# Moving the second batch's gates one chunk earlier in VectorE's order

## The chip, the cores and the metric

The kernel runs on one core of one Trainium2 chip. The metric is the device time of one execution in microseconds (us), the median of the timed runs. One further execution was taken with the hardware profiler; all rows below come from it. The engines are TensorE (PE in the profile, PEld for its weight loads), VectorE (DVE), ScalarE (ACT), GpSimd (POOL) and SyncE (SP, which here only starts transfers).

## The reference

A transformer block for two batches of 2048 tokens, width 256: linear attention with rotary keys and queries, then a feed-forward layer whose expert is chosen per batch. Six modulation vectors per batch come from a small product; the two gates `ga` and `gb` multiply what attention and the feed-forward layer add to `x`.

```python
mod = (_silu(L0_c) @ L0_wmod).reshape(L0_c.shape[0], 6, 1, -1)
sa, ca, ga, sb, cb, gb = (mod[:, 0], mod[:, 1], mod[:, 2], mod[:, 3], mod[:, 4], mod[:, 5])
ga = (2 * (ga >= 0) - 1) * jnp.maximum(jnp.abs(ga), 0.25)
gb = (2 * (gb >= 0) - 1) * jnp.maximum(jnp.abs(gb), 0.25)
h = _layernorm(x, axis=-1) * (1 + ca) + sa
x = x + ga * _L0_attn_ref(h, L0_attn_W_qkv, L0_attn_W_out)
h = _layernorm(x, axis=-1) * (1 + cb) + sb
x = x + gb * _L0_ffn_ref(h, L0_ffn_Wr, L0_ffn_br, L0_ffn_W1, L0_ffn_b1, L0_ffn_W2, L0_ffn_b2)
```

In `_L0_attn_ref`, queries and keys get the rotary embedding and `elu(.) + 1` as feature map; `kv` and `k_sum` are sums over all tokens of a batch, so all keys of a batch must be done before any of its attention outputs.

## The kernel before, in words

Each batch b (0, 1) is worked in NC = 4 chunks c of 512 tokens. Every engine has one written-out instruction list and runs it strictly in order; the engines meet only through semaphores. A call such as `k_feature(0, 1)` below means batch 0, chunk 1. For a chunk of the attention part the work goes through these steps:

- VectorE `norm_stats` (lines 724, 728) takes mean and variance; GpSimd `norm` (364 to 372) makes scale and offset; ScalarE `normalise_first` (528) applies them; TensorE `turn` (1048) transposes; ScalarE `modulate` (540) writes the modulated chunk twice, `hfull` and rounded `hhi`; GpSimd `h_low` (385) writes the remainder `hlo`.
- TensorE `k_product` and `q_product` (1016) multiply these with the weights into PSUM (`psK`, `psQ`).
- Keys: VectorE `k_products` (770, 771) multiplies with cosine and sine, GpSimd `k_rope` (406, 407) adds the halves, ScalarE `k_exp` (570 Exp, 571 ReLU), VectorE `k_feature` (778) joins them to the tile `kf`, TensorE `kth` (1138) accumulates the chunk's keys times its normalised inputs into `psG`. The last chunk's keys go in two halves.
- Queries, the same: VectorE `q_products` (748, 749), GpSimd `q_rope` (390, 391), ScalarE `q_exp` (564, 565), VectorE `q_feature` (754), which comes one chunk later in VectorE's order.

Gates. `gate_parts` (804, 806) makes a sign and a size for both batches, once, before the loop; they lie in `gsgn` and `gmag`, inside the part of `qf` that holds chunk 3's query features later. `gates(b)` joins them for one batch into the tile `gate`: two instructions of 64 partitions x 512 (line 812), as each batch's 64 rows are written to both halves of the partitions. `gates(0)` runs ahead of the loop. The gates of batch 0 are first read by `wout_g` (939), at the end of chunk 1; those of batch 1 by `wout_g` of batch 1 and by the expert weights' scaling.

VectorE's order in batch 0, chunk 1: `k_products`, `q_feature(0, 0)`, `q_products`, `k_feature`, `wout_g`. In chunk 2: `k_products`, `q_feature(0, 1)`, `q_products`, `gates(1)`, `norm_stats(0, 1, 0)` (first layer norm of batch 1, chunk 0), `k_feature`. In chunk 3: `k_products`, `norm_stats(0, 1, 1)`, `mod_columns(1)`, `k_feature`, `q_feature(0, 2)`.

TensorE's order from `q_product(0, 2)` on: `kth(0, 1)`, `mod_columns(1)` (1028), `k_product(0, 3)`, `q_product(0, 3)`, `kth(0, 2)`, `kth(0, 3)`. GpSimd's: `k_rope(0, 1)`, `q_rope(0, 1)`, `h_low(0, 3)`, `k_rope(0, 2)`, `q_rope(0, 2)`, `norm(0, 1, 0)`, `k_rope(0, 3)`. After `kth(0, 3)` follow the attention outputs of batch 0, batch 1's attention, and both batches' feed-forward products.

Of the kernel before, what the change touches and what calls it, by code (L numbers as in the profile page):

```python
# [63 lines left out]
def build(nc, x, wqk, wv, wout, wr, br, w1, b1t, w2, b2, c_t, wmod, eye, ropeq, ropek, mask_kv, mask_h, out):  # L64
    with ExitStack() as ctx:
# [639 lines left out]
        def _(dve):  # L705
# [3 lines left out]
            def mod_columns(n):  # L709

                dve.wait_ge(s_mc_ps, n + 1)
                o = modcol[:, :, 2 * n:2 * n + 2, :].rearrange("p b m k -> p (m k) b")
                ps = modcol_ps(n).rearrange("p (m b) -> p m b", b=B)
                dve.tensor_copy(o[:, 0:KD, :], ps[:, 0:KD, :])
                dve.tensor_scalar(o[:, KD:, :], ps[:, KD:, :], 1.0, None, ALU.add).then_inc(s_modcol, 1)

            def norm_stats(n, b, c):
                i = n * NC + c
                if n == 0:
                    dve.wait_ge(s_x[c], b * 16 + 16)  # L720
                else:
                    dve.wait_ge(s_x2, b * NC + c + 1)
                for r in range(TPC):
                    last = dve.bn_stats(stats[:, i, r, :], xres[:, b, TPC * c + r, :])  # L724
                last.then_inc(s_bn[n], 1)
                dve.wait_ge(s_bn[n], b * NC + c + 1)
                for r in range(TPC):
                    last = dve.bn_aggr(mv[:, i, r, :], stats[:, i, r, :])
                last.then_inc(s_mv[n], 1)
# [21 lines left out]
            def q_feature(b, c):  # L751

                dve.wait_ge(s_qe, 2 * (b * NC + c + 1))
                dve.scalar_tensor_tensor(qf[:, :, toks(c)], uq[:], 1.0, tq[:], ALU.min, ALU.add).then_inc(s_qf, 1)

            def k_products(b, c):
                dve.wait_ge(s_k, b * NC + c + 1)
                dve.wait_ge(s_const[CRK], 16)
                if b >= 1 and c == 0:
                    dve.wait_ge(s_qs, b * NC)  # L760
                if c >= 1:
                    dve.wait_ge(s_kf, b * KP + c)
                ps = psK[:].rearrange("p a (m n) -> p (a m) n", n=D)
                for r in K_PARTS[c]:
                    n = (r.stop - r.start) * 2
                    cos, sin = (rk[:, j, TPC * c + r.start:TPC * c + r.stop, :, :].rearrange("p t a j -> p (t a) j")
                                .unsqueeze(2).to_broadcast([P, n, HEADS, HALF]) for j in range(2))
                    i = ps[:, r, :].rearrange("p t (a h j) -> p (t a) h j", h=HEADS, j=HALF)
                    o = [t[:, r, :, :].rearrange("p t a (h j) -> p (t a) h j", j=HALF) for t in (tk, uk)]
                    dve.tensor_tensor(o[0], i, cos, ALU.mult)  # L770
                    dve.tensor_tensor(o[1], i, sin, ALU.mult).then_inc(s_km, 1)

            def k_feature(b, c):
                if c >= 2:
                    dve.wait_ge(s_G, b * KP + c - 1)
                for i, r in enumerate(K_PARTS[c]):
                    dve.wait_ge(s_ke, 2 * (b * KP + c + i + 1))
                    dve.scalar_tensor_tensor(kf[c % 2][:, r, :], uk[:, r, :, :].rearrange("p t a n -> p t (a n)"), 1.0,  # L778
                                             tk[:, r, :, :].rearrange("p t a n -> p t (a n)"),
                                             ALU.min, ALU.add).then_inc(s_kf, 1)  # L780

            def route_mean(b):

                dve.wait_ge(s_hT[1], b * NC + NC)
                dve.tensor_reduce(hsr[:], hsum[:], AX.X, ALU.add).then_inc(s_hsr, 1)
                dve.wait_ge(s_hsr, 3 * b + 1)
                dve.tensor_scalar(hmean[:], hsr[:], 1.0 / T, None, ALU.mult).then_inc(s_hm, 1)

            def route_index(b):

                dve.wait_ge(s_rt, b + 1)
                dve.wait_ge(s_const[CWR], 32)
                dve.tensor_tensor(score[:], route_ps(b)[0:1, 0, 0:E], br_sb[:], ALU.add).then_inc(s_hsr, 1)
                dve.wait_ge(s_hsr, 3 * b + 2)
                dve.max(top8[:], score[:]).then_inc(s_hsr, 1)
                dve.wait_ge(s_hsr, 3 * b + 3)
                if b >= 1:
                    dve.wait_ge(s_wl[0], 16 * b)
                dve.max_index(topi[:], top8[:], score[:]).then_inc(s_idx, 1)
# [105 lines left out]
            for b in range(B):  # L905

                for c in range(NC):
                    if c == NC - 1 and b >= 1:
                        route_index(b - 1)
                    if (b, c) not in EARLY:  # L910
                        k_products(b, c)
                    if c == NC - 1 and b == 0:
                        norm_stats(0, b + 1, 1)
                        mod_columns(1)
                    if c == NC - 1:
                        k_feature(b, c)
                    if c >= 1:
                        q_feature(b, c - 1)
                    if (b, c) == (B - 1, NC - 1):
                        h2_split(0)  # L920
                    elif c < NC - 1:
                        q_products(b, c)
                    if c == 2 and b == 0:
                        gates(1)
                    if b >= 1 and c == 0:
                        norm_stats(0, b, NC - 1)
                        norm_stats(1, b - 1, NC - 1)
                    if c == 2 and b >= 1:
                        route_mean(b - 1)
                    if c == 2 and b + 1 < B:  # L930
                        norm_stats(0, b + 1, 0)
                    if c < NC - 1:
                        k_feature(b, c)
                    if (b, c) == (0, 0):
                        norm_stats(0, b, NC - 1)
                    if c == 1:
                        dve.wait_ge(s_gates, b + 1)
                        dve.wait_ge(s_const[CWO], 16)
                        dve.tensor_tensor(wout_g[:], wout_sb[:],
                                          gate[:, b, 0, :].unsqueeze(1).to_broadcast([P, KD, D]),  # L940
                                          ALU.mult).then_inc(s_wog, 1)

                dve.wait_ge(s_rowmod, b + 1)
                dve.wait_ge(s_kf, b * KP + KP)
                dve.wait_ge(s_G, b * KP + KP)
                dve.wait_ge(s_ks, b + 1)
                for f in range(2):
                    last = dve.scalar_tensor_tensor(gsc[:, f, :], rowmod[:, b, 1, :], 1.0, psG[:, f, 0:D],
                                                    ALU.add, ALU.mult)
                last.then_inc(s_gsc, 1)  # L950
                dve.wait_ge(s_gsc, b + 1)
                for f in range(2):
                    last = dve.scalar_tensor_tensor(hm[:, f, :], rowmod[:, b, 0, :], ks[:, f:f + 1], gsc[:, f, :],
                                                    ALU.mult, ALU.add)
                last.then_inc(s_Hm, 1)
                den_scale(b, 0)
                q_products(b, NC - 1)

                dve.wait_ge(s_kv, b + 1)
                dve.wait_ge(s_const[CMK], 16)  # L960
                dve.tensor_tensor(kvbd.rearrange("p h f n -> p (h f) n"),
                                  psG[:, 1, 0:2 * P].rearrange("p (a n) -> p a n", n=P // 2),
                                  mkv[:].unsqueeze(1).to_broadcast([P, 2 * KD, P // 2]), ALU.mult).then_inc(s_kvb, 1)
                q_scale(b)
                den_scale(b, 1)

                den_scale(b, 2)
                q_feature(b, NC - 1)

                if b + 1 < B:  # L970
                    den_scale(b, 3)
                    residual(b, 0)
                    norm_stats(1, b, 0)
                    residual(b, 1)
                    norm_stats(1, b, 1)
                    norm_stats(0, b + 1, 2)
                    residual(b, 2)
                    k_products(b + 1, 0)
                    residual(b, 3)
                    norm_stats(1, b, 2)  # L980
# [5 lines left out]
            for t in range(B * NG):  # L986
                b, g, c, f = t // NG, t % NG, t // NF, t % NF
# [380 lines left out]
```

## Time and profile before

| what | value |
|---|---|
| median of 3 runs | 355.87 us (355.86 to 355.99) |
| time of the profiled execution | 356.51 us |
| span of its instructions | 354.7 us |
| mean granted TensorE clock | 0.99 of full speed |
| busy share of the span | PE 94%, PEld 82%, DVE 70%, ACT 45%, POOL 49% |

The span runs from the first to the last instruction of the profiled execution; its time includes what lies around that. A busy share is a mean over stages that are limited by different engines, so a stage has to be read by itself.

### The profile page before, as it was taken

How to read it: one execution, taken by the hardware profiler on the slowest of the kernel's cores; microseconds unless marked ns; L12 is line 12 of the kernel's file. 1: busy time of each engine (PE TensorE's matmuls, PEld its weight loads, DVE VectorE, ACT ScalarE, POOL GpSimd, SP SyncE). 2: the span in 40 equal slices, each digit the busy share in tenths (PEclk: the TensorE clock that was granted, in tenths of full speed). 3: DMA queues.
4: the chain of work that ended last, by engine and by line, in shares of the span. 5: the costliest groups of instructions: out<-in, count | busy, mean ns of one | idle time of the engine just before them, and what ended most of it. 6: DMA issues, size and time to landing. Idle time of an engine off the chain costs nothing.

```text
span 354.7 us, 5538 instructions
## 1 busy us (share of the span) xinstructions
PE 334.5 (94%) x2110; PEld 289.6 (82%) x2110; DVE 248.1 (70%) x410; ACT 161.0 (45%) x280; POOL 175.0 (49%) x180
## 2 busy tenths in 40 slices
PE   8899996999989888989999999999999999999996
PEld 4659795777877776678989899999999999999996
DVE  4576799759576677967899973747978796474442
ACT  1559654573668984145288422233432222222220
POOL 2447888279779575297999500004990740000000
PEclk9699999999999999999999999999999999999999
DMA  8990100000000007000000026100101001010011
GB/s 263 384 342 5 58 2 0 0 2 1 2 1 2 0 2 252 0 3 0 2 0 3 0 91 222 61 0 0 63 0 61 0 3 59 2 59 2 0 59 61
DMA packets 14620, 18.31 MB, mean 52 GB/s; under 512 B 1538, under 2 KB 12674, under 8 KB 14594
## 3 DMA queue, kind: packets, MB, share of 16 engines
q1 hardware_dynamic: 13794, 16.90, 14.2%
q10 hardware_dynamic: 800, 1.05, 0.9%
q8 instruction: 17, 0.28, 0.3%
q14 instruction: 9, 0.07, 0.1%
HBM read 13.76 MB, written 4.19 MB: 51 GB/s over the span
## 4 chain that ended last, share of the span: by engine, by line
PE 57%; DVE 14%; ACT 10%; POOL 7%; issue 7%; DMA 2%; SPq 1%; DVEq 0%; ACTq 0%; POOLq 0%
PE psT L1016 21%; PE psQ L1016 13%; PE psK L1016 11%; PE psQ L1184 3%; DMA rawcat<-wmod 2%; PE psG L1138 2%; PE psG L1184 2%; ACT hhi L540 2%; DVE a L868 2%; ACT hfull L540 2%; DVE stats L724 2%; PE psK L1092 1%; POOL hlo L385 1%; ACT uk L570 1%; POOL qs L400 1%
## 5 line engine op out<-in xcount | busy, mean ns | idle before, releaser
L619 ACT ACTIVATE act<-psT,b1c 128x512 f32<-128x512 f32 x64 | 43.9, 687 | 112.1 <-PE psT L1016 81.5
L868 DVE CAST a_late<-act 128x512 fp32r<-128x512 f32 x32 | 17.1, 535 | 31.9 <-ACT act L619 31.9
L412 POOL TENSOR_TENSOR w1split<-rawcat,w1split 128x256 fp32r<-128x256 f32 x16 | 15.0, 943 | 46.7 <-ACT w1split L603 46.7
L1016 PE MATMUL psT<-h2hi_even,w1split 128*128 128x512 f32 x128 | 35.7, 401 | 1.5 <-DVE h2lo_even L856 1.5
L1016 PE MATMUL psT<-h2hi_odd,w1split 128*128 128x512 f32 x128 | 35.2, 397 | 0.0
L868 DVE CAST a<-act 128x512 fp32r<-128x512 f32 x32 | 22.6, 705 | 18.0 <-ACT act L619 17.9
L1138 PE MATMUL psG<-xhat,kf 128*128 128x257 f32 x128 | 29.6, 383 | 4.4 <-DVE kf L778 3.4
L870 DVE TENSOR_TENSOR a<-act,a 128x512 fp32r<-128x512 f32 x32 | 32.5, 1016 | 1.1
L1138 PEld LDWEIGHTS psG<-xhat,kf 128*128 128x128 f32 x128 | 23.8, 189 | 9.8 <-DVE kf L778 5.2
L870 DVE TENSOR_TENSOR a_late<-act,a_late 128x512 fp32r<-128x512 f32 x32 | 28.6, 895 | 1.1
L1016 PEld LDWEIGHTS psT<-h2hi_even,w1split 128*128 128x128 f32 x128 | 22.1, 190 | 4.8 <-DVE h2lo_even L856 1.9
L724 DVE BATCH_NORM_STATS2 stats<-xres 128x6 f32<-128x256 f32 x64 | 22.3, 411 | 4.6 <-DMA xres<-x 4.4
L431 POOL TENSOR_TENSOR xres<-xres,gb_b 128x1024 f32<-128x1024 f32 x8 | 21.0, 2660 | 8.9 <-DVE gb_b L862 8.9
L1016 PEld LDWEIGHTS psT<-h2hi_odd,w1split 128*128 128x128 f32 x128 | 22.0, 190 | 2.9
L1016 PE MATMUL psK<-w2hi,a 128*128 128x256 f32 x128 | 23.7, 283 | 0.0
L1016 PE MATMUL psK<-w2hi,a_late 128*128 128x256 f32 x128 | 23.6, 282 | 0.0
L1016 PE MATMUL psQ<-w2hi,a_late 128*128 128x256 f32 x128 | 23.6, 282 | 0.0
L1016 PE MATMUL psQ<-w2hi,a 128*128 128x256 f32 x128 | 23.6, 282 | 0.0
L385 POOL TENSOR_TENSOR hlo<-hfull,hhi 128x1024 fp32r<-128x1024 f32 x7 | 16.6, 2369 | 12.2 <-ACT hhi L540 12.2
L1016 PEld LDWEIGHTS psK<-w2hi,a 128*128 128x128 f32 x128 | 20.9, 190 | 1.5 <-issue 0.2
L1016 PEld LDWEIGHTS psK<-w2hi,a_late 128*128 128x128 f32 x128 | 21.0, 191 | 1.3
L1016 PEld LDWEIGHTS psQ<-w2hi,a 128*128 128x128 f32 x128 | 20.9, 191 | 1.2
(163 smaller groups left out, 851.9 us busy)
## 6 DMA issues: line engine op xcount, KB each, us to landing
rawcat<-w SPq DMA_DIRECT2D x4, 1024.0 KB, 6.1
xres<-x SPq DMA_DIRECT2D x7, 512.0 KB, 9.4
out<-xres SPq DMA_DIRECT2D x7, 512.0 KB, 2.9
rq<-ropeq SPq DMA_DIRECT2D x4, 512.0 KB, 10.3
rawcat<-wmod SPq DMA_DIRECT2D x1, 1024.0 KB, 8.5
xres<-x ACTq DMA_DIRECT2D x1, 512.0 KB, 3.7
rawcat<-wmod SPq DMA_DIRECT2D x1, 512.0 KB, 5.7
tq<-wqk ACTq DMA_DIRECT2D x1, 512.0 KB, 6.9
```

The lines of the kernel that those rows point to most:

```text
L385: pool.tensor_tensor(hlo[j][:], hfull[j][:], hhi[j][:].bitcast(F32), ALU.subtract).then_inc(s_hlo, 1)
L400: pool.tensor_tensor(qs[c % 2][:], qf[:, :, toks(c)], rwide[c % 2].unsqueeze(1).to_broadcast([P, 2, CH]), ALU.mult).then_inc(s_qs, 1)
L412: pool.tensor_tensor(w1split[:, f, 1, :, :], w1raw[:, :, at], w1split[:, f, 0, :, :].bitcast(F32), ALU.subtract).then_inc(s_w1, 1)
L431: pool.tensor_tensor(v, v, gb_b2[:].unsqueeze(1).to_broadcast([P, TPC, D]), ALU.add).then_inc(s_xb, 1)
L540: last = act_e.activation(h[:, k, :], turn_ps(n, b, c)[:, k, :], ACT.Identity, bias=modcol[:, b, SA, k:k + 1], scale=modcol[:, b, CA, k:k ...
L619: act_e.activation(act[t % 2][:], psT[:, t % 2, :], ACT.Relu, bias=b1c[:, b, f:f + 1]).then_inc(s_act, 1)
L724: last = dve.bn_stats(stats[:, i, r, :], xres[:, b, TPC * c + r, :])
L868: dve.tensor_copy(ahi[t % RING], act[t % 2][:]).then_inc(s_ahi, 1)
L870: dve.tensor_tensor(alo[t % RING], act[t % 2][:], ahi[t % RING].bitcast(F32), ALU.subtract).then_inc(s_a, 1)
L1016: mm = pe.matmul(ps, lhs[k][a], rhs[k][r], start=first and j == 0, stop=last and j == len(passes) - 1, skip_group_check=shared)
L1138: mm = pe.matmul(psG[:, f, 0:D + 1], kf[c % 2][:, r, f * P:(f + 1) * P], xhat[c][:, r, :], start=(c == 0 and r == 0), stop=(c == NC - 1 an ...
L1184: mm = pe.matmul((psG, psQ)[c % 2][:, r // 2, (r % 2) * D:(r % 2 + 1) * D], qs[c % 2][:, f, r * P:(r + 1) * P], kvw[:, f, :], start=(f == ...
```

## The change

`gates(1)` is called in VectorE's list one chunk earlier: behind `q_products(0, 1)` and ahead of `k_feature(0, 1)`, instead of behind `q_products(0, 2)` and ahead of `norm_stats(0, 1, 0)`. Its two instructions, their operands and their semaphores stay as they are, and no other engine's list changes.

```diff
                     elif c < NC - 1:
                         q_products(b, c)
-                    if c == 2 and b == 0:
+                    if c == 1 and b == 0:
                         gates(1)
```

## Rows read from the trace of the kernel before

**Rows 1.** The page: its span, and the chain that ended last by engine.
```profile
span 354.7 us, 5538 instructions
...
PE 57%; DVE 14%; ACT 10%; POOL 7%; issue 7%; DMA 2%; SPq 1%; DVEq 0%; ACTq 0%; POOLq 0%
```

**Rows 2.** Chain in order of time, 50 to 62 us: start, duration, what.
```profile
51.09 0.69 DVE gate L812
...
51.80 1.70 DVE gate L812
...
53.53 1.42 DVE stats L724 x4
...
61.57 0.48 PE psG L1138
```

**Rows 3.** Timeline, VectorE: start, duration, line, operation, tiles; in brackets idle before, releaser.
```profile
21.59 1.38 DVE L812 SCALAR_TENSOR_TENSOR gate<-qf 64x512 f32<-64x512 f32 x2
...
38.78 1.22 DVE L749 TENSOR_TENSOR uq<-psQ,rq 128x1024 f32<-128x1024 f32 x1
42.41 1.50 DVE L778 SCALAR_TENSOR_TENSOR kf<-uk,tk 128x1024 f32<-128x1024 f32 x1 [2.42 <-ACT tk L571]
43.84 0.68 DVE L939 TENSOR_TENSOR wout_g<-wout_sb,gate 128x512 f32<-128x512 f32 x1
...
45.58 1.21 DVE L771 TENSOR_TENSOR uk<-psK,rk 128x1024 f32<-128x1024 f32 x1
46.97 1.60 DVE L754 SCALAR_TENSOR_TENSOR qf<-uq,tq 128x1024 f32<-128x1024 f32 x1 [0.19 <-ACT tq L565]
...
49.85 1.21 DVE L749 TENSOR_TENSOR uq<-psQ,rq 128x1024 f32<-128x1024 f32 x1
51.09 2.40 DVE L812 SCALAR_TENSOR_TENSOR gate<-qf 64x512 f32<-64x512 f32 x2
...
55.26 1.19 DVE L778 SCALAR_TENSOR_TENSOR kf<-uk,tk 128x1024 f32<-128x1024 f32 x1
...
60.83 0.69 DVE L778 SCALAR_TENSOR_TENSOR kf<-uk,tk 128x512 f32<-128x512 f32 x1
```

**Rows 4.** Timeline, GpSimd, 39 to 55 us.
```profile
39.05 1.28 POOL L407 TENSOR_TENSOR tk<-tk,uk 128x512 f32<-128x512 f32 x1
40.29 1.30 POOL L390 TENSOR_TENSOR tq<-tq,uq 128x512 f32<-128x512 f32 x1
41.53 1.30 POOL L391 TENSOR_TENSOR tq<-tq,uq 128x512 f32<-128x512 f32 x1
45.13 2.37 POOL L385 TENSOR_TENSOR hlo<-hfull,hhi 128x1024 fp32r<-128x1024 f32 x1 [2.29 <-ACT hhi L540]
47.46 2.25 POOL L406 TENSOR_TENSOR tk<-tk,uk 128x512 f32<-128x512 f32 x1
...
51.14 1.80 POOL L390 TENSOR_TENSOR tq<-tq,uq 128x512 f32<-128x512 f32 x1 [0.18 <-DVE uq L749]
52.91 1.74 POOL L391 TENSOR_TENSOR tq<-tq,uq 128x512 f32<-128x512 f32 x1
```

**Rows 5.** Timeline, ScalarE, the ReLU of chunks 1 and 2.
```profile
41.33 1.05 ACT L571 ACTIVATE tk<-tk 128x1024 f32<-128x1024 f32 x1
...
51.97 1.04 ACT L571 ACTIVATE tk<-tk 128x1024 f32<-128x1024 f32 x1
```

**Rows 6.** Timeline, TensorE and its weight loads: the keys' products of chunks 1, 2.
```profile
43.97 3.34 PEld L1138 LDWEIGHTS psG<-xhat,kf 128*128 128x128 f32 x16 [0.50 <-DVE kf L778]
...
56.51 3.74 PE L1138 MATMUL psG<-xhat,kf 128*128 128x257 f32 x16 [1.38 <-DVE kf L778]
```

**Rows 7.** Busy time in two stretches: length, each engine's (instructions), clock, DMA share, GB/s.
```profile
9.00:14.00 5.00, 3.26 (x21) 2.50 (x22) 2.62 (x12) 2.90 (x7) 2.03 (x5) 0.65 1.02 397
49.00:56.50 7.50, 6.13 (x40) 5.22 (x39) 7.35 (x13) 3.83 (x4) 6.54 (x5) 1.00 0.00 0
```

**Rows 8.** Timeline, SyncE's transfers, 33 to 36 us.
```profile
34.16 0.37 SPq L325 DMA_DIRECT2D xres<-x  x1
```

## The prediction, made before the changed kernel was run

> **What bounds the kernel now.** I read the page first. It gives the span, and its chain of work that ended last has 57% on PE and 14% on DVE [rows 1]. Neither share says what happens around the moved call, so the next view is the chain in order of time, cut to the stretch of batch 0, chunks 1 to 3. There both instructions of `gates(1)` stand on the chain itself, at 51.09 and 51.80 us, and the chain runs on from them through VectorE alone until `kth(0, 3)` starts on TensorE at 61.57 [rows 2]. So in its old place the call is paid for in full: 2.40 us. Then I read the timelines of the four engines in the same stretch. The reader is to see two things. First, in the new place VectorE waits: `q_products(0, 1)` ends at 38.78 + 1.22 = 40.00 and `k_feature(0, 1)` starts only at 42.41, an idle of 2.42 us that ends with the ReLU of ScalarE [rows 3, 5]. Second, GpSimd works without a break through that wait, 39.05 to 42.83 [rows 4].
>
> **What a gate instruction costs.** The same two instructions for batch 0 took 1.38 us together at 21.59, 0.69 each; at 51.09 they took 2.40, and the chain splits that into 0.69 and 1.70 [rows 2, 3]. The difference is GpSimd. At 51.14 GpSimd's L390 starts 0.05 after the first gate and takes 1.80 instead of 1.30: up to 51.78, when the gate is over, it does not get on. The second gate starts at 51.80 and ends at 53.50: 1.01 longer than 0.69, that is, it gets on at 52.81, just before L390's end at 52.94. L391 then starts at 52.91 and takes 1.74, again held to the gate's end [rows 3, 4]. The same is to be seen at `q_feature(0, 1)` (46.97, 1.60) against L385 (45.13 to 47.50) and L406 (47.46, 2.25), and at `k_feature(0, 1)` (42.41, 1.50) against L391 (to 42.83) [rows 3, 4]. So a VectorE instruction with both inputs in SBUF and a GpSimd instruction run one after the other, and the two engines take turns: whoever waits gets on next. I use these terms: VectorE gets on 0.13 before GpSimd's recorded end (47.50 less 47.36, 52.94 less 52.81); GpSimd ends 1.15 after VectorE's end for an L390 or L391 (52.94 less 51.78, 54.65 less 53.50).
>
> The Trainium skill has this as a rule (SBUF — State Buffer, Who interferes with whom): the port pair that VectorE shares with GpSimd is an exclusive lock, and a VectorE instruction with two SBUF inputs and a GpSimd instruction that reads SBUF block each other for a whole instruction. It speaks against the new place, where GpSimd is never idle. With it the sum is the one below, 1.51 us; without it, each gate at its bare 0.69, it would be 1.73, the first rival.
>
> **The new place, step by step** (times are estimates from the rows).
> - Gate one is issued at 40.03; L407 holds GpSimd to 40.33, so it runs 40.20 to 40.89. L390, waiting since 40.29, ends at 40.89 + 1.15 = 42.04. Gate two runs 41.91 to 42.60. L391 ends at 43.75 (before: 42.83).
> - `k_feature(0, 1)` could start at 42.63 but is held by L391 to 43.62, and with 1.19 ends at 44.81 instead of 43.91: **0.90 later**. The idle of 2.42 us thus hides most, not all, of the call. Without that idle the whole 2.57 (40.03 to 42.60) would be on VectorE.
> - Nothing else is late by L390 and L391: GpSimd's next step and ScalarE's `q_exp(0, 1)` both come behind ScalarE's copies for chunk 3, which ended shortly before 45.13 [rows 4]. The ReLU that ends at 42.38 rests on L407, which keeps its time.
> - VectorE's next steps, `wout_g` and `k_products(0, 2)`, go 0.90 later: L771 ends at 46.79 + 0.90 = 47.69. `wout_g` (0.68, from 44.74 to 45.42) holds back L385 from 45.13 to 45.42, so that it ends at 47.65 instead of 47.50.
> - `q_feature(0, 1)` was held by L385 to 47.36. Now it comes at 47.61, after L385 lets go at 47.52, and ends at 48.82 instead of 48.57. **The 0.90 has shrunk to 0.25**, as what was a wait for GpSimd is gone. GpSimd's L406 and L407 end 0.25 later, and ScalarE's ReLU of `k_exp(0, 2)` at 53.01 + 0.25 = 53.26 [rows 5].
> - `q_products(0, 2)` ends at 51.06 + 0.25 = 51.31.
>
> **The old place.** `norm_stats(0, 1, 0)` now follows at once. From its start to the start of `k_feature(0, 2)` lie 55.26 less 53.53 = 1.73 us [rows 2, 3], so VectorE is ready at 53.06. But the ReLU is ready at 53.26, and GpSimd's `q_rope(0, 2)`, no longer interrupted, runs 51.36 to 53.88, so `k_feature(0, 2)` gets on at 53.75 and ends at 54.94 instead of 56.45: **1.51 us earlier**. From `q_products(0, 2)` to `norm_stats` lay 2.45 (51.08 to 53.53, the 2.40 with their lags); 2.45 less 0.25 for the late `q_feature`, 0.20 for the ReLU and 0.49 for L391 is 1.51.
>
> **TensorE.** `kth(0, 1)` starts at 43.97 + 0.90 = 44.87. Behind it in TensorE's order stand `mod_columns(1)`, `k_product(0, 3)` and `q_product(0, 3)`, then `kth(0, 2)`. Behind that block TensorE waited 1.38 for `k_feature(0, 2)`, to 56.51, so the block ended at 55.13 [rows 6]. Now it ends at 56.03, so `kth(0, 2)` starts there instead of 56.51, and TensorE is free at about 59.8. `kth(0, 3)` needs its keys: VectorE's steps from `k_feature(0, 2)` to the first half of `k_feature(0, 3)` have no wait between them [rows 2, 3], so that half ends at 60.83 + 0.69 less 1.51 = 60.01. Its ReLU hangs on GpSimd and ScalarE steps that come behind `k_feature(0, 2)` too, and moves along. So `kth(0, 3)` starts 1.51 earlier, at 60.06, with only 0.3 left before TensorE itself would set it.
>
> **After it.** The chain from 61.57 on starts with this product [rows 2]; nothing behind it waits for a load that starts at a fixed time, since the last of batch 1's inputs was asked for at 34.16 [rows 8], and all stages of batch 1 hang on it. I carry the 1.51 to the end. No DMA, copy or semaphore is added.
>
> **The sum.** The profiled execution took 356.51 with a span of 354.7; it lies 0.64 above the median of the timed runs, 355.87. 356.51 less 1.51 is 355.0 for a profiled execution, and 355.87 less 1.51 gives **354.4 us**. A change of 0.2%, 0.71 us, is what a measurement of this kernel can tell from none.
>
> **Bounds of the unknown.** The new meeting of gate and GpSimd is not in the trace. If gate and GpSimd don't hinder each other there, `k_feature(0, 1)` keeps its time, the ReLU is ready at 53.01, L391 ends near 53.66, and `k_feature(0, 2)` runs 53.53 to 54.72: 1.73. If `k_feature(0, 2)` also gets on ahead of L391, at 53.03, 2.23. If all three GpSimd instructions go first, the gates run 42.70 to 44.09 and `k_feature(0, 1)` ends at 45.3, 1.39 late; carried through the same steps, that leaves about 1.05. I take the middle case, as rows 3 and 4 show turns taken at every meeting.
>
> **Rivals.**
> - *More than that*, 1.73 to 2.23, so 353.6 to 354.1: no hindrance in the new place. Against it stand the three meetings above. 0.10.
> - *Hidden for a good part or wholly*, gain 0 to 0.9, so 355.0 to 355.9. Two ways. `q_feature(0, 1)` and L406 meet at 47.6 to 47.7; if L406 gets on first, `q_feature` ends at 50.1, and by the same steps `k_feature(0, 2)` ends at 56.2: a gain of 0.25. At 51.09 against 51.14 VectorE came first by 0.05 [rows 3, 4], and here its instruction stands ready earlier. Or TensorE's block, 0.90 later, is longer than I make it, and the 0.3 is used up; each tenth more costs a tenth. 0.20, of which 0.13 within 0.2%.
> - *Slower*: TensorE's clock. In the stretch 9 to 14 us TensorE was idle for 1.74 of 5 us and its granted clock was 0.65 [rows 7], near the lower of its two levels, 1.2 and 2.4 GHz, for part of the time. The change lengthens the wait before `kth(0, 1)` from 0.50 [rows 6] to about 1.40. If the clock fell there for as long as that stretch, 5 us of the block behind it would take 5 / 0.65 = 7.7 us, 2.7 longer; 1.8 (0.3 + 1.51) can be spared, and the end would come 0.9 later than before: 356.8. It decides once that block is over 1.8 us longer. Against it: the wait of 1.38 before `kth(0, 2)`, in a stretch with 1.37 of 7.5 us idle, passed at clock 1.00 [rows 6, 7]. 0.08.
>
> **How the numbers follow.** My forecast, a gain of 0.9 to 2.0, has 0.62; with the first rival's 0.10 and the 0.07 of the second that still exceed 0.71 us, faster has 0.79, the same 0.13, slower 0.08. The range reaches up to a gain of 0.4 (355.5), down to the end of the first rival with a little more, 2.3 (353.6); beyond lie the rest of the second rival and the third.
>
> **What would show it.** Gates near 40.0 to 42.6 with one of them, or an L390, over 1 us; `k_feature(0, 1)` ending near 44.8; `q_feature(0, 1)` near 1.2 us long instead of 1.60; L390 and L391 of chunk 2 near 1.3 each; `kth(0, 2)` near 56.0, right behind `q_product(0, 3)`; `kth(0, 3)` near 60.1. Wrong would be `kth(0, 1)` over a microsecond late, a `kth(0, 3)` that starts right at TensorE's previous end, a granted clock under 1.00 between 44 and 56, or a wait behind 66 us that was not there and gives the time back.

## The result: 0.36% faster, and where the profile shows it

| | before | changed |
|---|---|---|
| median | 355.93 us (16 runs, 355.40 to 356.92) | 354.82 us (16 runs, 353.96 to 355.52) |
| profiled execution | 356.51 us, span 354.7 | 355.39 us, span 353.6 |

The ratio is 0.9964, with a 95% interval of 0.9956 to 0.9973: 1.0 to 1.6 us off. The forecast was 354.4 in a range of 353.6 to 355.5.

The page of the changed kernel, its span and its chain by engine, against [rows 1]. VectorE's share has grown from 14% to 17% although the kernel is faster; the share says nothing about gain or loss.

```profile
span 353.6 us, 5538 instructions
...
PE 57%; DVE 17%; ACT 8%; issue 7%; POOL 7%; DMA 2%; SPq 1%; DVEq 0%; ACTq 0%; POOLq 0%
```

The timeline of the changed kernel, VectorE's and then GpSimd's, ScalarE's and TensorE's instructions that answer to [rows 3 to 6]. In this execution L749 of `q_products(0, 1)` starts at 38.91 instead of 38.78, so 0.13 is to be taken off each time before it is compared with one of the kernel before.

```profile
38.91 1.21 DVE L749 TENSOR_TENSOR uq<-psQ,rq 128x1024 f32<-128x1024 f32 x1
40.15 2.58 DVE L812 SCALAR_TENSOR_TENSOR gate<-qf 64x512 f32<-64x512 f32 x2
42.77 2.21 DVE L778 SCALAR_TENSOR_TENSOR kf<-uk,tk 128x1024 f32<-128x1024 f32 x1
44.90 0.68 DVE L939 TENSOR_TENSOR wout_g<-wout_sb,gate 128x512 f32<-128x512 f32 x1
...
47.76 1.21 DVE L754 SCALAR_TENSOR_TENSOR qf<-uq,tq 128x1024 f32<-128x1024 f32 x1
...
53.49 1.68 DVE L778 SCALAR_TENSOR_TENSOR kf<-uk,tk 128x1024 f32<-128x1024 f32 x1 [0.31 <-ACT tk L571]
...
40.42 1.76 POOL L390 TENSOR_TENSOR tq<-tq,uq 128x512 f32<-128x512 f32 x1
42.12 1.76 POOL L391 TENSOR_TENSOR tq<-tq,uq 128x512 f32<-128x512 f32 x1
45.26 2.54 POOL L385 TENSOR_TENSOR hlo<-hfull,hhi 128x1024 fp32r<-128x1024 f32 x1 [1.37 <-ACT hhi L540]
...
52.80 1.30 POOL L391 TENSOR_TENSOR tq<-tq,uq 128x512 f32<-128x512 f32 x1
...
52.35 1.04 ACT L571 ACTIVATE tk<-tk 128x1024 f32<-128x1024 f32 x1
...
45.03 3.74 PE L1138 MATMUL psG<-xhat,kf 128*128 128x257 f32 x16 [1.00 <-DVE kf L778]
...
55.55 0.63 PE L1016 MATMUL psQ<-hlo,wqk_hi 128*128 128x512 f32 x2
56.02 3.63 PE L1138 MATMUL psG<-xhat,kf 128*128 128x257 f32 x16
```

The gates fill VectorE's wait of 2.42 us and collide there with L390 and L391, which take 1.76 each instead of 1.30. The keys of chunk 1 then wait for L391 and take 2.21. `q_feature(0, 1)`, 1.60 long before, is 1.21: its wait for L385 is gone. TensorE starts chunk 2's key product at 56.02 right behind the query product, with no wait left.

The chain of the changed kernel in order of time, 36 to 66 us, against [rows 2]. The gates are on it still, in the new place; the last product of the keys starts at 60.30 instead of 61.57.

```profile
41.03 1.55 DVE gate L812
...
42.77 2.21 DVE kf L778
...
60.30 3.75 PE psG L1138 x16
```

### The profile page after: what moved, and what is told of

It is laid out like the page before. It is cut to its first block, busy times and chain, and to the rows that moved or that the text cites. A ratio compares the mean times of both kernels' runs of the same rounds, so it can differ in the third digit from the quotient of the medians.

```text
span 353.6 us, 5538 instructions
## 1 busy us (share of the span) xinstructions
PE 334.9 (95%) x2110; PEld 290.3 (82%) x2110; DVE 249.1 (70%) x410; ACT 161.1 (46%) x280; POOL 175.3 (50%) x180
## 3 DMA queue, kind: packets, MB, share of 16 engines
q10 hardware_dynamic: 800, 1.05, 0.9%
## 4 chain that ended last, share of the span: by engine, by line
PE 57%; DVE 17%; ACT 8%; issue 7%; POOL 7%; DMA 2%; SPq 1%; DVEq 0%; ACTq 0%; POOLq 0%
PE psT L1016 21%; PE psQ L1016 13%; PE psK L1016 11%; PE psQ L1184 3%; DMA rawcat<-wmod 2%; PE psG L1138 2%; PE psG L1184 2%; DVE a L868 2%; DVE kf L778 2%; DVE stats L724 2%; PE psK L1092 2%; ACT uk L570 1%; POOL tk L406 1%; POOL qs L400 1%; DVE tk L770 1%
## 5 line engine op out<-in xcount | busy, mean ns | idle before, releaser
L385 POOL TENSOR_TENSOR hlo<-hfull,hhi 128x1024 fp32r<-128x1024 f32 x7 | 16.8, 2394 | 11.6 <-ACT hhi L540 11.6
```

The source lines that it names most:

```text
L385: pool.tensor_tensor(hlo[j][:], hfull[j][:], hhi[j][:].bitcast(F32), ALU.subtract).then_inc(s_hlo, 1)
```

## The experiments

My theory: VectorE and GpSimd take turns by whole instructions, so the new place costs 0.9 us at the keys of chunk 1, of which 0.25 remains; the old place was on the chain in full. The plain rival: all that counts is that the call has left its old place. In the traces I measure the *last key product*, `kth(0, 3)`, from the start of L749 of `q_products(0, 1)` in the same execution, as the beginning of the program shifts from execution to execution: 61.57 less 38.78 = 22.79 before, 60.30 less 38.91 = 21.39 changed.

**The changed kernel again,** beside the next three runs.

> The changed kernel once more, as the yardstick for the three runs beside it. Both theories: about 1.1 us under the kernel before, as first measured (ratio 0.9964), with the keys' last product 1.2 to 1.5 us earlier than before.

354.60 us, ratio 0.9959 (0.9941 to 0.9978). Last key product at 59.55 less 38.20 = 21.35. The trace repeats within 0.04.

**The gates in the wait for the key sums.**

```diff
-                    if c == 1 and b == 0:
-                        gates(1)
...
+                if b == 0:
+                    gates(1)
                 dve.wait_ge(s_rowmod, b + 1)
```

> gates(1) goes into VectorE's wait for the key sums behind chunk 3, where GpSimd has only two short instructions left. My theory (the new place costs something, because the gates and GpSimd hold each other up and the keys of chunk 1 come 0.9 us late): with no such meeting the keys of chunk 1 are on time, each gate takes 0.69, and the last keys' product starts 0.2 to 0.35 us earlier than in the changed kernel; time 1.3 to 1.7 us under the kernel before. Rival (all that counts is that the call has left its old place): same as the changed kernel within 0.1 us at that product.

354.21 us, ratio 0.9951 (0.9934 to 0.9969). The timeline, VectorE and TensorE:

```profile
39.12 1.21 DVE L749 TENSOR_TENSOR uq<-psQ,rq 128x1024 f32<-128x1024 f32 x1
42.74 1.50 DVE L778 SCALAR_TENSOR_TENSOR kf<-uk,tk 128x1024 f32<-128x1024 f32 x1 [2.41 <-ACT tk L571]
...
47.30 1.60 DVE L754 SCALAR_TENSOR_TENSOR qf<-uq,tq 128x1024 f32<-128x1024 f32 x1 [0.19 <-ACT tq L565]
...
62.61 1.39 DVE L812 SCALAR_TENSOR_TENSOR gate<-qf 64x512 f32<-64x512 f32 x2
64.29 0.75 DVE L948 SCALAR_TENSOR_TENSOR tk<-rowmod,psG 128x256 f32<-128x256 f32 x2 [0.28 <-ACT ks L555]
...
60.21 3.74 PE L1138 MATMUL psG<-xhat,kf 128*128 128x257 f32 x16 [1.28 <-DVE kf L778]
```

Last key product at 21.09: 1.70 earlier than before and 0.26 to 0.30 earlier than the changed kernel, inside the theory's bounds. The gates take 1.39 and hide whole; 0.28 of the wait is left. This is the predicted case without hindrance (1.73). By the timed runs it lies 0.4 below the changed kernel, but the intervals overlap; only the trace tells the two apart.

**Four gate instructions in the new place.** The first two are run again with the same values, behind a wait for the first two.

```diff
-                for to in range(B):
+                for n, to in [(n, to) for n in range(1 + b) for to in range(B)]:
+                    if n == 1 and to == 0:
+                        dve.wait_ge(s_gchain, 3)
...
+                    if b == 1 and n == 0 and to == 1:
+                        last.then_inc(s_gchain, 1)
```

> The two gate instructions are run twice in the new place, with the same values. My theory: the third and fourth are no longer hidden, the keys of chunk 1 end 1.3 to 1.5 us later than in the changed kernel, TensorE's block behind them becomes the bound, so that the product of chunk 2's keys starts right behind the query product near 57.4 and the last keys' product near 61.2; time about 1.0 us above the changed kernel and 0 to 0.4 under the kernel before. Rival (the wait of 2.4 us in the new place hides instructions at their bare 0.69 each, so four of them need 2.8): keys of chunk 1 at most 0.4 us later than in the changed kernel, time within 0.3 us of it.

358.24 us, ratio 1.0064 (1.0046 to 1.0083): 3.6 above the changed kernel. Both expectations fell. The timeline, VectorE, GpSimd, TensorE:

```profile
39.59 4.96 DVE L814 SCALAR_TENSOR_TENSOR gate<-qf 64x512 f32<-64x512 f32 x4
44.58 1.23 DVE L778 SCALAR_TENSOR_TENSOR kf<-uk,tk 128x1024 f32<-128x1024 f32 x1
45.72 2.85 DVE L943 TENSOR_TENSOR wout_g<-wout_sb,gate 128x512 f32<-128x512 f32 x1
...
44.68 3.34 POOL L385 TENSOR_TENSOR hlo<-hfull,hhi 128x1024 fp32r<-128x1024 f32 x1 [1.38 <-ACT hhi L540]
...
45.86 5.42 PE L1142 MATMUL psG<-xhat,kf 128*128 128x257 f32 x16 [2.40 <-DVE kf L778]
```

The keys of chunk 1 come 1.4 us later, as expected. What I had missed stands behind them: by their end, at 45.81, L385 has been issued (44.68) and waits for them, so the next turn is GpSimd's, and `wout_g`, 0.68 us of work, takes 2.85. In the changed kernel the keys end at 42.77 + 2.21 = 44.98 and L385 comes at 45.26: 0.28 us too late to take the turn. The second thing: behind a wait of 2.40, TensorE's product took 5.42 instead of 3.74. The windows view (columns as in [rows 7]) shows a granted clock of 0.50, the lower level of 1.2 GHz:

```profile
46.00:48.00 2.00, 2.00 (x8) 1.73 (x9) 2.00 (x1) 0.49 (x1) 2.00 (x1) 0.81 0.00 0
48.00:50.00 2.00, 2.00 (x6) 1.54 (x6) 2.00 (x3) 0.00 (x0) 0.02 (x1) 0.50 0.04 8
50.00:52.00 2.00, 2.00 (x14) 1.79 (x12) 1.97 (x2) 0.00 (x0) 1.08 (x1) 0.84 0.00 0
```

The slow product does not set the end in this trace: the last key product, at 63.28 less 38.34 = 24.94, still waits 1.11 for VectorE. It is 3.6 later than in the changed kernel, which is the whole loss.

**Three gate instructions,** to tell a lost turn from a cost that grows evenly. The diff is against the run with four.

```diff
-                for n, to in [(n, to) for n in range(1 + b) for to in range(B)]:
+                for n, to in [(0, 0), (0, 1), (1, 0)][:2 + b]:
```

> Three gate instructions instead of two in the new place (the first is run again, same values). My theory after the run with four: VectorE and GpSimd take turns at whole instructions, and wout_g behind the keys of chunk 1 loses its turn to GpSimd's remainder for chunk 3 (L385) once that is issued while the keys' instruction still runs, that is, once the keys end over about 0.3 us later than in the changed kernel. So one instruction more ends the keys 0.7 us later but the next key products 2.7 to 3.1 us later, wout_g takes over 2.5 us, and the time is 2.7 to 3.1 us above the changed kernel, near 357.5. Rival (the cost grows evenly with the instructions; four cost 3.6): 1.8 us above the changed kernel, near 356.5.

357.60 us, ratio 1.0041 (1.0026 to 1.0056); by the ratios 2.7 above the changed kernel. Timeline, VectorE, GpSimd, TensorE:

```profile
43.77 1.23 DVE L778 SCALAR_TENSOR_TENSOR kf<-uk,tk 128x1024 f32<-128x1024 f32 x1
44.92 2.85 DVE L943 TENSOR_TENSOR wout_g<-wout_sb,gate 128x512 f32<-128x512 f32 x1
...
44.58 2.64 POOL L385 TENSOR_TENSOR hlo<-hfull,hhi 128x1024 fp32r<-128x1024 f32 x1 [1.39 <-ACT hhi L540]
...
45.05 3.74 PE L1142 MATMUL psG<-xhat,kf 128*128 128x257 f32 x16 [1.69 <-DVE kf L778]
...
62.48 3.74 PE L1142 MATMUL psG<-xhat,kf 128*128 128x257 f32 x16 [1.31 <-DVE kf L778]
```

One instruction of 0.69 more, and the last key product is at 62.48 less 38.23 = 24.25, 2.9 later. L385 was issued 0.42 before the keys' end at 45.00, and `wout_g` lost its turn. The clock did not fall here: behind a wait of 1.69 the product took 3.74, with the granted clock at 1.00 from 44 to 52 us. So the loss of the turn alone makes this step.

**Four gate instructions, and `wout_g` elsewhere.**

```diff
-                    if c == 1:
+                    if c == (NC - 1, 1)[b]:
                         dve.wait_ge(s_gates, b + 1)
```

> Four gate instructions in the new place, as before, but wout_g of batch 0 goes behind chunk 3's query features, so that nothing of VectorE's stands behind the keys of chunk 1 that could lose a turn to L385. My theory: VectorE's key products are only 0.8 us later than in the changed kernel (3.7 in the run with wout_g in its place). What then sets the end is TensorE: with a wait of 2.4 us before the keys' product of chunk 1 its clock falls again, that product takes over 5 us, the product of chunk 2's keys starts about 3 us later than in the changed kernel, and the time is 2.2 to 2.6 us above the changed kernel. If the clock does not fall: 0.8 to 1.0 above it. Rival (the four instructions cost their 3.6 us whatever stands behind them): 3.6 above it.

356.28 us, ratio 1.0008 (0.9996 to 1.0019). VectorE's key products start at 45.21 less 37.61 = 7.60 after the mark, against 45.50 less 38.91 = 6.59 in the changed kernel and 48.50 less 38.34 = 10.16 with `wout_g` in its place: 1.0 late instead of 3.6. The rest of the chain, in order of time, runs through TensorE without a break:

```profile
45.13 5.42 PE psG L1142 x16
50.55 1.68 PE psT L1032 x16
52.23 2.94 PE psK L1020 x24
55.17 2.80 PE psQ L1020 x12
57.97 6.96 PE psG L1142 x32
```

And the windows view of the same run, one stretch:

```profile
46.00:47.00 1.00, 1.00 (x3) 0.78 (x3) 1.00 (x2) 0.00 (x0) 1.00 (x1) 0.50 0.00 0
```

The product takes 5.42 again, behind a wait of 2.39, and the clock is at 0.50. In this trace TensorE sets the end, as the prediction's third rival had it, at a wait 1.4 longer than the changed kernel's. The key sums' first use (L948, here L952) comes at 65.25 less 37.61 = 27.64, against 64.38 less 38.91 = 25.47: 2.2 later. The median, though, is only 1.6 above the changed kernel by the ratios, under the 2.2 to 2.6 that I expected. The trace itself is 2.0 longer than the changed kernel's from L804, the first step of the gates, to the end (335.3 against 333.3), but its part ahead of the mark was 1.3 us shorter; whether that is so in all runs isn't known. The mean granted clock was 0.984 to 0.986 in five of the ten timed runs, the profiled one among them, and 0.990 in the other five, where it may not have fallen at all; yet the two groups' medians, 356.33 and 356.24, hardly differ. What the fall adds to the median stays open.

**Four gate instructions in the old place** (the kernel before, with the repetition).

> The kernel before with its two gate instructions run twice in the old place. My theory (the old place is paid for in full): the keys of chunk 2 end 2.4 us later than before, and so does at least the start of the last keys' product; TensorE's wait before chunk 2's product grows from 1.4 to 3.8 us, so its clock may fall, which adds up to 1.5; time 2.3 to 3.9 us above the kernel before. Rival (part of the old place was hidden too): under 2 us above it.

359.61 us, ratio 1.0097 (1.0075 to 1.0120): 3.5 above. Timeline, VectorE and TensorE, and below it one stretch of the windows view:

```profile
50.70 4.79 DVE L814 SCALAR_TENSOR_TENSOR gate<-qf 64x512 f32<-64x512 f32 x4
...
57.27 1.19 DVE L778 SCALAR_TENSOR_TENSOR kf<-uk,tk 128x1024 f32<-128x1024 f32 x1
...
58.51 10.05 PE L1142 MATMUL psG<-xhat,kf 128*128 128x257 f32 x32 [3.77 <-DVE kf L778]
```

```profile
60.00:64.00 4.00, 4.00 (x11) 3.17 (x10) 3.48 (x13) 2.22 (x5) 3.92 (x7) 0.50 0.00 0
```

4.79 against 2.40: every added microsecond reaches the keys of chunk 2 (57.27 less 38.40 = 18.87 after the mark, 55.26 less 38.78 = 16.48 before, so 2.39 later). The key sums' first use (L952) comes at 68.90 less 38.40 = 30.50, against 65.65 less 38.78 = 26.87 before: 3.6 later. The clock adds the other 1.2: two products of 16 take 10.05 behind a wait of 3.77, and 7.11 in the timeline of the run above. The old place was paid for in full.

**The gates ahead of the loop.**

```diff
             gates(0)
+            gates(1)
...
-                    if c == 1 and b == 0:
-                        gates(1)
```

> gates(1) runs right behind gates(0), ahead of the loop. My theory: 1.4 us of VectorE time ahead of the first key products, of which about 0.45 reaches the chain, because GpSimd's remainder for chunk 1 is held up for that long; the rest is hidden behind it. So 1.2 to 1.35 us under the kernel before, about as the changed kernel. Rival (only the old place counts): as the run in the key-sum wait. Second rival (the start of the loop is on the chain in full): 0.3 us under the kernel before.

355.15 us, ratio 0.9977 (0.9966 to 0.9988), 0.5 above the repeat of the changed kernel. My estimate was too good. The first of `k_rope(0, 0)` ran here

```profile
26.83 1.30 POOL L406 TENSOR_TENSOR tk<-tk,uk 128x512 f32<-128x512 f32 x1 [0.25 <-DVE uk L771]
```

waiting for VectorE's key products, which end at 26.74, not for GpSimd's remainder. It starts 6.72 after L804 (at 20.11), and 26.25 less 20.14 = 6.11 after it in the kernel before, so 0.61 reaches the chain, not 0.45. 1.70 less 0.61 would still be 1.1, and the profiled execution shows 0.97 from L804 to the end: 333.59, against 334.56 before. The last 0.1 is the pace of `k_product(1, 0)`, 3.07 here and 2.96 before, of which more below. Neither rival fits (0.3, or the 1.6 of the key-sum wait).

**The changed kernel with `wout_g` elsewhere,** the same edit to `wout_g` as above, two gate instructions.

> The changed kernel with wout_g of batch 0 behind chunk 3's query features, in VectorE's wait for the key sums. My theory: VectorE's key products of chunk 2 come 0.6 us earlier, but the query features of chunk 1 are then held by GpSimd's L385 again, so only 0.25 us of it is left, all of what the collision in the new place cost: the last keys' product 0.2 to 0.3 us earlier than in the changed kernel, as in the run with the gates in the key-sum wait; time 0.2 to 0.3 below the changed kernel. Rival (0.6 us of VectorE work off the chain is worth 0.6): 0.5 to 0.6 below it.

354.30 us, ratio 0.9946 (0.9926 to 0.9965). Timeline, VectorE, GpSimd, TensorE:

```profile
47.19 1.34 DVE L754 SCALAR_TENSOR_TENSOR qf<-uq,tq 128x1024 f32<-128x1024 f32 x1
...
45.08 2.37 POOL L385 TENSOR_TENSOR hlo<-hfull,hhi 128x1024 fp32r<-128x1024 f32 x1 [1.37 <-ACT hhi L540]
...
59.85 3.74 PE L1138 MATMUL psG<-xhat,kf 128*128 128x257 f32 x16 [0.39 <-DVE kf L778]
```

The key products start at 44.92 less 38.74 = 6.18 after the mark, 0.4 earlier (0.6 expected), but `q_feature` then waits for L385 again (1.34), and the last key product is at 59.85 less 38.74 = 21.11, 0.24 to 0.28 earlier than in the changed kernel: at that point the theory's number, not the rival's 0.6. From L804 to the end the trace is 0.3 to 0.5 shorter than the changed kernel's two. By the timed runs the gain is the rival's, 0.5 to 0.6 (the ratio is 0.0013 to 0.0018 lower), but the intervals overlap, so they don't settle it. This version and the one with the gates in the key-sum wait have the lowest medians measured, and their traces are 0.3 us better than the changed kernel's.

## Why the prediction was right, and where it was not

- **The cost of a gate and the turns**: right. Predicted 40.03 to 42.60; measured 40.15 to 42.73, which less 0.13 is 40.02 to 42.60. Keys of chunk 1 end: 44.81; 44.98 less 0.13 = 44.85. The Trainium skill's exclusive lock (SBUF — State Buffer, Who interferes with whom) agrees with the meetings shown here, those with L385, L390, L391, L406 and L407. It does not with GpSimd's L366 of 128x4 elements: in the kernel before, `q_feature(0, 0)` starts at 36.29, 0.09 behind L366, and takes its bare 1.21, and L366 its usual 1.02; there the measurement decides. The order of turns is read from the rows.
- **0.90 shrinks to 0.25**: right. `q_feature` ends at 48.82 by the estimate, 48.84 by the trace, and the run without `wout_g` there showed that L385 takes it back. ReLU: 53.26 and 53.26.
- **The old place**: right in size. Keys of chunk 2 end at 55.04 (predicted 54.94); L390 started at 51.54 less 0.13 = 51.41 (predicted 51.36), and L391 ended at 53.97 (53.88), which makes up the 0.10. The run with four instructions there showed the price paid in full.
- **TensorE**: `kth(0, 2)` at 55.89 (predicted 56.03), `kth(0, 3)` at 60.17 (60.06). 22.79 less 21.39: a gain of 1.40 at that point, of the 1.51 forecast. TensorE waited 0.65 for these keys, where the estimate had left only 0.3.
- **Carrying it to the end**: short by a little. `k_product(1, 0)` takes 3.07 on the changed kernel's chain and 2.96 before, with the granted clock at 1.00 both times: 0.11. That is not the move's doing, as both paces occur with the gates in either place (3.07 also with four instructions in the old one, 2.96 also with three in the new one); its cause stays open. From L804 to the end the changed kernel takes 333.33, 334.56 before: 1.23 gained. By the medians it is 1.11, and the forecast of 1.51 lies inside the interval.
- **The bound "all three GpSimd instructions go first" does not hold.** I carried keys that end at 45.3, 1.39 late, through "the same steps" and got a gain of 1.05. But L385 is issued at 45.13 and would wait for them. No run has just that case; the run with three gate instructions shows that keys 0.7 later than in the changed kernel already cost 2.9, as `wout_g` loses its turn to L385. The slower side was nearer than any of my rivals said: 0.28 us away, and by a turn, not by the clock.
- **The clock rival**: it did not happen here (waits of 1.00, and 1.69 with three instructions, left the clock at 1.00), but the mechanism is real: behind 2.39, 2.40 and 3.77 us it fell to 0.50. Its price was too high in the rival: 2.7 by the estimate, while the product behind 2.39 and 2.40 took 5.42 instead of 3.74, 1.68 longer.

## What to carry to other kernels

Before work is moved into an engine's wait, look at what the engine it shares a resource with does in that wait, and then one step further: whether the instruction behind the wait still gets its turn first. Here the call was hidden but for 0.25 us, and in the run with one instruction more the last key product came 2.9 later. A wait in which the other engine has next to nothing to do (here that for the key sums, with one short instruction of GpSimd's beside the gates) hid the same call whole.

## What the runs showed that I had not expected

The beginning of the program differs by up to 1.5 us from one profiled execution to the next (L804, ahead of anything that the kernels change, starts between 18.99 and 20.50), more than the change is worth. One part of it is TensorE: it makes the first key products at the lower clock, and when the clock rises differs. The timeline of the changed kernel:

```profile
13.80 5.56 PE L1092 MATMUL psK<-tq,hfull 128*128 128x256 f32 x16
```

and of its repeat:

```profile
13.84 4.84 PE L1092 MATMUL psK<-tq,hfull 128*128 128x256 f32 x16
```

The windows view of the changed kernel, 15.5 to 17.5 us:

```profile
15.50:17.50 2.00, 2.00 (x6) 1.63 (x5) 1.62 (x8) 0.26 (x1) 0.66 (x2) 0.50 1.02 373
```

and of its repeat:

```profile
15.50:17.50 2.00, 2.00 (x9) 1.68 (x8) 1.69 (x8) 0.05 (x1) 0.44 (x2) 0.80 1.03 371
```

The same 16 products take 5.56 us with the clock at 0.50 in that stretch and 4.84 with 0.80. The timed runs of one kernel scatter by up to 1.8 us; that this is the cause was not traced run by run, but it is why differences of 0.3 us are read here from traces, from a mark behind the beginning.
